# Edge positions spread by a broadcast transfer instead of matmuls, with deeper message rings, in a graph kernel

## The edit

The spread matmuls and their two PSUM banks go. The plan stage turns `drel` once by seven matmuls, copies it to SBUF on ScalarE and stores it flat in a new DRAM table of float16 (`table_d`). In the message stages ScalarE's queue loads that table, four batches at a time, by a transfer that writes the same 2048 values to all 128 partitions, into a ring of three; `turn` reads the ring in place of PSUM. The rings of `turned`, `msg`, `ps_m` and `ps_a` go from three to four (`QR`), that of the VectorE one-hots too (`HR`, also in the degree stage), and the sums run three batches behind the combine in place of two (`BEHIND`); VectorE's `chain` then lags four batches behind `hot`. TensorE's program loses helper arguments; it was written out batch by batch before and still is.

```diff
-HR = 3
+HR, QR, BEHIND = 4, 4, 3
+DB, DR = 4, 3
 W = P + J
 EW = -(-NCHUNK // 3)
 EPS = 1e-5
...
+        flat = sb("flat", [S // 7, 7, P], F16)
+        s_drel, s_flat, s_flat_t, s_d = sem("s_drel"), sem("s_flat"), sem("s_flat_t"), sem("s_d")
...
-                nc.vector.tensor_scalar(m.drel[:], loc[:], -1.0, None, ALU.add)
+                nc.vector.tensor_scalar(m.drel[:], loc[:], -1.0, None, ALU.add).then_inc(s_drel, 1)
...
+                pe.wait_ge(s_drel, 1)
+                R = S // 7
+                for k in range(7):
+                    last = nc.tensor.matmul(ps_s[1][0:R, k // 4, (k % 4) * P:(k % 4 + 1) * P], m.drel[:, k * R:(k + 1) * R], m.ident_h[:],
+                                            start=True, stop=True)
+                last.then_inc(s_flat, 1)
+
+            @block.scalar
+            def _(act):
+                R = S // 7
+                act.wait_ge(s_flat, 1)
+                nc.scalar.copy(flat[:, 0:4, :].rearrange("r k e -> r (k e)"), ps_s[1][0:R, 0, :]).then_inc(s_flat_t, 1)
+                nc.scalar.copy(flat[:, 4:7, :].rearrange("r k e -> r (k e)"), ps_s[1][0:R, 1, 0:3 * P]).then_inc(s_flat_t, 1)
+                act.wait_ge(s_flat_t, 2)
+                act.dma_start(m.table_d.rearrange("o (k r e) -> r (o k) e", k=7, r=R), flat[:]).then_inc(s_d, 16)
+                act.wait_ge(s_d, 16)
...
-    AR = 2 if degrees else 3
+    AR = 2 if degrees else QR
...
-            turned, msg = sb("turned", [P, 3, CH]), sb("msg", [P, 3, CH])
-            ps_d, ps_m = pb("ps_d", 512), pb("ps_m", 512, 3)
+            turned, msg = sb("turned", [P, QR, CH]), sb("msg", [P, QR, CH])
+            d_ring = sb("d_ring", [P, DR, DB * CH], F16)
+            ps_m = pb("ps_m", 512, QR)
         ps_a = pb("ps_a", 1024 if degrees else 512, AR)
...
-                lag = 2 if degrees else 3
+                lag = 2 if degrees else BEHIND + 1
...
+                    def load_drel(g):
+                        if g >= DR:
+                            act.wait_ge(s_turned, 2 * DB * (g - DR + 1))
+                        act.dma_start(d_ring[:, g % DR, :], m.table_d[0:1, g * DB * CH:(g + 1) * DB * CH].to_broadcast([P, DB * CH])).then_inc(s_d[g % DR], 16)
+
                     def turn(i):
-                        act.wait_ge(s_drow, i + 1)
-                        if i >= 3:
-                            act.wait_ge(s_pq, i - 2)
-                        to = turned[:, i % 3, :]
-                        nc.scalar.activation(to, ps_d[:, i % 2, :], ACT.Abs, bias=m.minus_lane[:]).then_inc(s_turned, 1)
+                        g = i // DB
+                        if i % DB == 0:
+                            if g + DR - 1 < NB // DB:
+                                load_drel(g + DR - 1)
+                            act.wait_ge(s_d[g % DR], 16 * (g // DR + 1))
+                        if i >= QR:
+                            act.wait_ge(s_pq, i - QR + 1)
+                        to = turned[:, i % QR, :]
+                        nc.scalar.activation(to, d_ring[:, g % DR, i % DB * CH:(i % DB + 1) * CH], ACT.Abs, bias=m.minus_lane[:]).then_inc(s_turned, 1)
                         act.wait_ge(s_turned, 2 * i + 1)
                         nc.scalar.activation(to, to, ACT.Relu, bias=m.one[:], scale=-1.0).then_inc(s_turned, 1)
 
+                    for g in range(DR - 1):
+                        load_drel(g)
                     turn(0)
                     turn(1)
                     for i in range(NB):
                         if i + 2 < NB:
                             turn(i + 2)
                         act.wait_ge(s_pq, i + 1)
-                        if i >= 3:
-                            act.wait_ge(s_seg, i - 2)
-                        nc.scalar.activation(msg[:, i % 3, :], ps_m[:, i % 3, :], ACT.Relu).then_inc(s_msg, 1)
+                        if i >= QR:
+                            act.wait_ge(s_seg, i - QR + 1)
+                        nc.scalar.activation(msg[:, i % QR, :], ps_m[:, i % QR, :], ACT.Relu).then_inc(s_msg, 1)
 
...
-                def spread(i, b):
-                    if started(i, 2):
-                        pe.wait_ge(s_turned, 2 * i - 2)
-                    for j in range(4):
-                        last = nc.tensor.matmul(ps_d[:, b % 2, j * P:(j + 1) * P], m.drel[:, bass.ds(4 * i + j, 1)].to_broadcast([P, P]), m.ident_h[:],
-                                                start=True, stop=True)
-                    last.then_inc(s_drow, 1)
-
-                def combine(i, b):
-                    landed = due(b)
-                    rows, slots = addressed([row(b, j) for j in range(4)]), addressed([slot(b, j) for j in range(4)])
...
-                def segment(i, b):
+                def segment(i):
                     pe.wait_ge(s_hot, i + 1)
                     pe.wait_ge(s_msg, i + 1)
-                    if started(i, 3):
-                        pe.wait_ge(s_chain, 4 * i - 8)
+                    if i >= QR:
+                        pe.wait_ge(s_chain, 4 * (i - QR + 1))
                     for j in range(4):
-                        last = nc.tensor.matmul(ps_a[:, b % 3, j * P:(j + 1) * P], msg[:, b % 3, j * P:(j + 1) * P], onehot[:, b % 3, j, :], start=True, stop=True)
+                        last = nc.tensor.matmul(ps_a[:, i % QR, j * P:(j + 1) * P], msg[:, i % QR, j * P:(j + 1) * P], onehot[:, i % HR, j, :], start=True, stop=True)
                     last.then_inc(s_seg, 1)
 
...
+                def segment(i):
                     pe.wait_ge(s_hot, i + 1)
                     pe.wait_ge(s_msg, i + 1)
-                    if started(i, 3):
-                        pe.wait_ge(s_chain, 4 * i - 8)
+                    if i >= QR:
+                        pe.wait_ge(s_chain, 4 * (i - QR + 1))
                     for j in range(4):
-                        last = nc.tensor.matmul(ps_a[:, b % 3, j * P:(j + 1) * P], msg[:, b % 3, j * P:(j + 1) * P], onehot[:, b % 3, j, :], start=True, stop=True)
+                        last = nc.tensor.matmul(ps_a[:, i % QR, j * P:(j + 1) * P], msg[:, i % QR, j * P:(j + 1) * P], onehot[:, i % HR, j, :], start=True, stop=True)
                     last.then_inc(s_seg, 1)
 
-                def sum_rows(i, b):
-                    fetch(i, b)
-                    landed, rows = due(b), addressed([row(b, j) for j in range(4)])
...
-                    static = isinstance(i, int)
-                    if not static or i + 2 < NB:
-                        spread(i + 2, b + 2)
-                    if not static or i < NB:
-                        fetch(i, b)
-                    if started(i, 2):
-                        segment(i - 2, b - 2)
-                    if not static or i < NB:
-                        combine(i, b)
-
-                if not degrees:
-                    spread(0, 0)
-                    spread(1, 1)
-                turns = NB // 6
-                for b in range(6):
-                    batch(b, b)
-                for t in range(1, turns):
-                    for b in range(6):
-                        batch(6 * t + b, b)
-                for i in range(6 * turns, NB + (0 if degrees else 2)):
-                    batch(i, i)
+                    if i < NB:
+                        fetch(i)
+                    if i >= BEHIND:
+                        segment(i - BEHIND)
+                    if i < NB:
+                        combine(i)
+
+                for i in range(NB + (0 if degrees else BEHIND)):
+                    batch(i)
...
+    m.table_d = nc.dram_tensor("table_d", [1, S * P], F16, kind="Internal").ap()
```

More of the change, by code:

```diff
@@ L751, in edge_stage @@
         s_prow, s_n, s_chain, s_zero, s_root = sem("s_prow"), sem("s_n"), sem("s_chain"), sem("s_zero"), sem("s_root")
-        s_drow, s_turned, s_pq, s_msg, s_hot, s_seg, s_gap = (sem(n) for n in ("s_drow", "s_turned", "s_pq", "s_msg", "s_hot", "s_seg", "s_gap"))
+        s_turned, s_pq, s_msg, s_hot, s_seg, s_gap = (sem(n) for n in ("s_turned", "s_pq", "s_msg", "s_hot", "s_seg", "s_gap"))
+        s_d = [sem(f"s_d{r}") for r in range(DR)]
         s_out, s_q, s_go = [sem("s_out0"), sem("s_out1")], [sem("s_q0"), sem("s_q1")], sem("s_go")
@@ L889, in _, with fetch, due, row @@
                 word = {}
[L891 to L902, removed]
+                def fetch(i):
+                    if i % 2 == 0:
+                        word[0] = load(mybir.EngineType.PE, m.steps[0:1, 2 * i:2 * i + 4])
+                def due(i):
+                    return [nc.tensor.compute_val(word[0][i % 2 * 2 + k] & 127) for k in range(2)]
+                def row(i, j):
+                    return ring[:, bass.ds(word[0][i % 2 * 2] // (1 << (7 + 6 * j)) % 64 * W, F)]
+                def slot(i, j):
+                    return q_ring[:, bass.ds(word[0][i % 2 * 2 + 1] // (1 << (7 + 5 * j)) % 32 * P, P)]
                 def addressed(aps):
@@ L907, in addressed, with combine @@
                     return aps
-                def started(i, at):
```

(64 more changed lines are left out.)

## The computation

```python
# first block: agg = segment_sum((X * norm_src)[src], dst) * norm_dst
# second block, twice (row = src, col = dst):
m = jnp.concatenate([h[row], h[col]], axis=-1)
m = jax.nn.relu(m @ msg_W1[l].T + msg_b1[l])
m = m @ msg_W2[l].T + msg_b2[l]
agg = jax.ops.segment_sum(m, col, num_segments=h.shape[0])
upd = jnp.concatenate([h, agg], axis=-1) @ upd_W[l].T + upd_b[l]
h = _layer_norm(h + upd, ln_g[l], ln_b[l])
```

## Where the time went without the edit

| | |
|---|---|
| time, median of 3 runs | 3980.89 us (3979.35 to 3981.22) |
| profiled execution | 3969.48 us, span 3967.8 us |
| busy share of the span | PE 79%, PEld 69%, DVE 77%, ACT 66%, POOL 46% |
| share of the DMA queue q1 of 16 engines | 45.5% |
| mean granted TensorE clock | 0.943 of full speed |

### One profiled run, no edit

One profiled execution on the slowest core, in us unless ns is written; L12 is line 12 of the kernel. 1 busy time (PEld: TensorE's weight loads), 2 busy tenths in 40 slices (PEclk: granted clock), 3 DMA queues, 4 the chain that ended last, 5 costly groups with the idle time before them and its releaser, 6 DMA issues. The chain is left out here.

```text
span 3967.8 us, 93833 instructions
## 1 busy us (share of the span) xinstructions
PE 3142.1 (79%) x24519; PEld 2744.3 (69%) x24519; DVE 3052.9 (77%) x9551; ACT 2621.8 (66%) x5983; POOL 1813.2 (46%) x1684
## 2 busy tenths in 40 slices
PE   4966546666799777776899998888878999986665
PEld 3733335555555666666899998777768999985555
DVE  9999746566799899984566666999945666669998
ACT  3789628788444677764566665666645666649999
POOL 0000167776000344447777742444467777603332
PEclk9999967778899899998999999999989999999999
DMA  0046413444688799992344544888833445537786
GB/s 18 2 154 224 154 45 95 106 126 126 204 282 283 276 332 334 332 320 81 97 125 141 153 140 159 285 278 278 279 122 90 120 136 150 153 120 255 265 268 213
DMA packets 446075, 726.52 MB, mean 183 GB/s; under 512 B 111352, under 2 KB 113528, under 8 KB 445768
## 3 DMA queue, kind: packets, MB, share of 16 engines
q1 hardware_dynamic: 379912, 594.12, 45.5%
q0 software_dynamic: 37632, 77.15, 7.9%
q10 hardware_dynamic: 28224, 51.39, 3.4%
HBM read 387.53 MB, written 334.68 MB: 182 GB/s over the span
## 5 line engine op out<-in xcount | busy, mean ns | idle before, releaser
L840 DVE SCALAR_TENSOR_TENSOR edges_acc<-edges_acc,keep,edges_ps_a 128x128 f32 (+1 forms) x2352 | 820.0, 349 | 352.7 <-issue 155.4
L808 POOL DMA_INDIRECT ring<-table_p,esrc x784 | 860.2, 1097 | 268.7 <-issue 207.8
L928 PE MATMUL edges_ps_m<-ring,ident 128*128 x3136 | 633.2, 284 | 82.9 <-issue 30.9
L1253 ACT ACTIVATE nodes_z<-nodes_y,nodes_shift,nodes_rstd 128x128 f32<-128x128 f32 x1176 | 487.2, 493 | 257.5 <-DVE nodes_shift L1384 256.9
L929 PE MATMUL edges_ps_m<-edges_q_ring,edges_turned 128*128 x3136 | 613.8, 278 | 0.0
L1212 POOL TENSOR_TENSOR nodes_extra<-ub,deg 128x512 f32<-128x512 f32 x196 | 203.7, 1039 | 884.1 <-DVE nodes_b_out L1408 446.8
L885 ACT ACTIVATE edges_msg<-edges_ps_m 128x512 f32<-128x512 f32 x392 | 234.1, 597 | 528.9 <-PE edges_ps_m L929 521.1
L928 PEld LDWEIGHTS edges_ps_m<-ring,ident 128*128 128x128 f32 x3136 | 480.3, 193 | 90.8 <-issue 53.2
L825 DVE TENSOR_TENSOR edges_onehot<-iota,drel 128x512 f32<-128x512 f16 x392 | 272.0, 695 | 294.4 <-PE edges_ps_a L938 294.4
L929 PEld LDWEIGHTS edges_ps_m<-edges_q_ring,edges_turned 128*128 128x128 f32 x3136 | 483.0, 195 | 0.0
L950 PE MATMUL edges_ps_a<-ring,edges_onehot 128*128 x1568 | 301.3, 355 | 193.4 <-DVE edges_acc L840 103.6
(11 more groups left out here) (289 smaller groups left out, 6807.9 us busy)
## 6 DMA issues: line engine op xcount, KB each, us to landing
table_q<-nodes_q_out ACTq DMA_DIRECT2D x196, 256.0 KB, 3.5
table_p<-nodes_p_out SPq DMA_DIRECT2D x196, 256.0 KB
table_b<-nodes_b_out SPq DMA_DIRECT2D x196, 256.0 KB, 2.8
edges_q_ring<-table_q SPq DMA_DIRECT2D x196, 256.0 KB
table_t<-edges_acc SPq DMA_DIRECT2D x196, 256.0 KB
nodes_in_a<-table_t SPq DMA_DIRECT2D x196, 256.0 KB
nodes_in_c<-table_b SPq DMA_DIRECT2D x196, 256.0 KB, 3.4
table_s<-edges_acc SPq DMA_DIRECT2D x98, 264.0 KB
```

What stands on the lines that cost most here:

```text
L808: nc.gpsimd.indirect_dma_start(out=ring[:, e % RE * W:e % RE * W + P], out_offset=None, in_=table[:, :], in_offset=bass.IndirectOffsetOnAx ...
L840: nc.vector.scalar_tensor_tensor(out=to, in0=to, scalar=m.keep[:, s:s + 1], in1=ps_a[:, i % AR, where(j):where(j) + F], op0=ALU.mult, op1= ...
L928: nc.tensor.matmul(to, m.ident[:], rows[j], start=True, stop=False)
L1253: nc.scalar.activation(dst[:, b, j * D:(j + 1) * D], src[:, b, j * D:(j + 1) * D], ACT.Identity, scale=rstd[:, b % 2, j, :], bias=shift[:, ...
```

## Expected

TensorE was taken to bound the middle of the message stages, gathers their head. Savings of 33 us per message stage, 66 in all, plus 3 us in the degree stage gave 3912 us, range 3886 to 3946.

## On the chip

Run time went down by 2.4%.

The changed kernel takes 3879.23 us in the median of 8 runs (3874.66 to 3884.14) against 3974.4 us for the kernel before on the same chip: ratio 0.9761, 95% interval 0.9745 to 0.9776. The median of the kernel before was 3980.89 us in the 3 runs that stood with the forecast, so 6.5 us of the difference in time come from that base; as a saving, 95 us is at the upper end of what the range allowed (35 to 95 us).

The account below looks back on a forecast made before the run.

Parts of the forecast that it names:

- The main cause: Middle of the message stages: TensorE is never idle, so the spread's freed time shortens each batch from 3.00 to about 2.73 us.
- 0.27 us: Message stages: time the spread holds TensorE in each batch, read from 2003.86 to 2004.13, all of it expected as saving.
- the 111 batches that the forecast counted: Message stage after 2100 us: the batches left after the first 85, each saving 0.27 us, 30 us in all.
- nothing is gained in the head: Message stage from 1800 to 2000: TensorE waits for gathered rows, so no gain; the stretch before 2100 saves a few us.
- The pace of the gathers: Head of the message stages: GpSimd issues gathers without a break, about 1.4 us each with the gap ahead of it.
- The 3 us for the degree stage: Degree stage: the deeper one-hot ring was to save 3 us.
- The broadcasts, expected to be cheap: Message stages: 0.5 MB per four batches, some 48 GB/s beside 152, on a queue of their own.
- The rival of the forecast: Message stages: broadcasts delay gathered rows, gather pace 10% worse, about 4010 us; slower was given 0.04.

## Afterwards

### Why the prediction was right on the cause and too small on the size

**The main cause.** TensorE bound the message stages, and taking off it the four matmuls per batch that spread the edges' places over the partitions (the spread) took 0.32 us from each batch of four steps (3.00 to 2.68 us). With the spread gone and all rings as shallow as before, the kernel took 3876 us (ratio to the kernel before 0.9756), as good as the whole change (0.9761); with the spread matmuls put back on top of that, written to banks that nobody reads, it took 3982 us (1.0012) and the batch was 3.00 us again. The prediction named this path and this cause, and that ScalarE and VectorE would keep up: they are busy 71 and 77 of 100 us at the new batch.

**The batch saved more than was read.** The forecast took 0.27 us, from the spread's first weight load to the sums' first. In the steady stretch this is 0.28 us, and the eight loads behind it took 0.94 us, without the spread 0.89 us. The float16 matmuls thus cost 0.05 us in the group behind them. The batch period of the two traces tells it outright; the gap between two starts did not. This step had the right mechanism and a size too small. On the 111 batches that the forecast counted that is 111 x 0.05 = 5.6 us a stage.

**The step that failed: nothing is gained in the head.** The head is the first part of a message stage, where TensorE often waits for rows that GpSimd gathers. The forecast drew its line at 2100 us, held the batches before that (85) to be bound by gathers, and gave all of them 3 us. But TensorE was already busy 98.9% from 2000 to 2100 (922 records, 33 batches) and did 861 / 24 = 35.9 batches there after the change. From 1900 to 2000, at 89% before, it did 31.0, not 29.1. Over the three windows from 1800 GpSimd issued 232 gathers, not 222. The new kernel was 4.0 batches ahead at 2100, worth 4.0 x 2.68 = 10.7 us, and it had begun 3.7 us later: 14.4 us in place of 3. So a stage comes to 30 + 5.6 + 14.4 us, less the 2.4 us by which the end behind the last combine grew (8.2 to 10.6 us, and 8.2 us again with the rings as shallow as before): 47.6 us, against 47 measured and 33 forecast.

**The pace of the gathers was taken as fixed, and it was not.** It was read as about 1.4 us for a gather with its gap, whatever the batch. Where TensorE was busy without a pause, GpSimd ran in step with VectorE's one-hots (the matrices with which TensorE sums messages by node, made by comparing `drel` with an iota), about 2 gathers to a batch (from 2100 to 2200, 68 in 33.4 batches before and 76 in 37.4 after). Before (the timeline of GpSimd and VectorE, one batch):

```profile
2002.33 0.69 DVE L825 TENSOR_TENSOR edges_onehot<-iota,drel 128x512 f32<-128x512 f16 x1 [0.56 <-PE edges_ps_a L938]
2002.39 1.45 POOL L808 DMA_INDIRECT ring<-table_p,esrc  x1 [0.30 <-issue]
...
2004.14 0.94 POOL L808 DMA_INDIRECT ring<-table_p,esrc  x1 [0.30 <-PE edges_ps_m L929]
```

and after:

```profile
2157.86 0.94 POOL L829 DMA_INDIRECT ring<-table_p,esrc  x1 [0.30 <-issue]
...
2158.73 0.69 DVE L846 TENSOR_TENSOR edges_onehot<-iota,drel 128x512 f32<-128x512 f16 x1 [0.24 <-PE edges_ps_a L959]
...
2159.11 1.13 POOL L829 DMA_INDIRECT ring<-table_p,esrc  x1 [0.30 <-issue]
```

A gather that starts 0.06 us into the one-hot takes 1.45 us, one that starts 0.38 us into it 1.13 us, an undisturbed one 0.94 us. With gaps of 0.30 us, 0.94 + 1.45 + 0.60 = 2.99 us matches the old batch, and 0.94 + 1.13 + 0.60 = 2.67 us the new one. The shorter batch thus leaves less stretch: the mean gather fell from 1097 to 1011 ns. When the one-hot read its iota from PSUM, no gather took over 0.99 us. That saved 32 us with the spread put back on TensorE (3982.5 to 3950.8 us) and 13 us without it (3875.6 to 3862.4 us). So the gathers do hold the head back, as the forecast held, but not by a fixed pace. The difference of the two savings is the part of the gain that comes with the gathers: 18 us by the launches, 10 us by the stage lengths, of the 107 us that the spread matmuls cost. That the two engines lock in step is read from the timelines; that a one-hot which reads a float16 iota from SBUF holds the gather is shown by the run. That run also made the iota float32, so the place of the input is the likely reason but not shown apart from its type.

**Terms that came out smaller or nil.** The 3 us for the degree stage did not come: 458.2 us before, 458.8 us after and 458.8 us with the rings back at three, so a fourth one-hot buffer is worth nothing there. The broadcasts, expected to be cheap, are: with the spread matmuls put back they are left as pure extra work, and the launch was 0.1% longer (-0.1 to 0.4%). The trace shows a small price at the start of a stage: the first combine comes 14.0 us after the first gather, before 9.8 us, and also 14.0 us with the spread put back. It waits for the first eight tiles of the destination ring, with 1.5 MB of broadcasts issued beside them. That these delay the tiles is argued, not tried. The clock granted to TensorE, which had then run nothing for 21 us, fell too: 0.86 of full speed from 1800 to 1900, so in part the lower of its two levels (1.2 and 2.4 GHz), against 0.95 before. What that cost was not tried either.

**The rival of the forecast**, that broadcasts delay the gathered rows, did not occur: the DMA share in the saturated stretch rose from 0.50 to 0.70, GpSimd issued more gathers there, 76 for 70 in 100 us, and TensorE stayed busy all the time.

### What to carry to other kernels

Price an instruction taken from a saturated engine by the whole period of the loop, since what follows it may shrink too, and do not let the gain begin only where a round window ends: here the windows at 88.9% and 98.9% busy already gained (31.0 batches for 29.1, and 35.9 for 32.9). Where another engine feeds the loop, do not take its pace as a constant: see whether its instructions are stretched by those that the loop places beside them. Try a deeper ring by itself before keeping it: here the four-deep rings and the third batch behind gained nothing, and the end of a stage was 2.4 us longer with them.

### What the runs showed of the hardware

A gather issued by GpSimd takes 0.94 us alone and up to 1.47 us when it starts under a VectorE tensor_tensor with two float16 inputs in SBUF; with one of the inputs in PSUM, as float32, it never took over 0.99 us, while the VectorE instruction itself stayed at 0.69 us. Over 784 gathers this makes (1097 - 944) ns x 784 = 120 us of GpSimd time before the change and 53 us after it. The order of the starts decides: in the four kernels whose iota lies in SBUF, the 968 gathers over 0.97 us in the timelines of the two message stages all started 0.04 to 0.53 us into a one-hot and ended 0.80 to 0.83 us after it, while a gather that was already running when the one-hot began took 0.94 to 0.95 us. The Trainium skill states in its GPSIMD Engine Reference, section Specifications, that GpSimd's SBUF interfaces are shared with VectorE and that VectorE instructions with two SBUF inputs contend for them. The runs agree, with 1.45 us for the longest gather with the iota in SBUF and 0.99 us with it in PSUM (both with the broadcast and the shallow rings), and they show that the issue of a gather by DMA is touched too. VectorE's sums into the accumulators, with one input in PSUM, stretched no gather: in the run with the iota from PSUM they stayed as they were.

The eight float32 weight loads of the sums took about 0.05 us more with the four float16 spread matmuls in front: 0.94 or 0.95 us from their first load to the next group's in two kernels, and 0.89 or 0.90 us without the spread in two more.
